# Cross-attention on eight cores: three zero matmuls at the start cut from 512 columns to 18

**Profile.** One profiled execution on the slowest core, in us unless ns is written; L12 is line 12 of the kernel. 1 busy time (PEld: TensorE's weight loads), 2 busy tenths in 40 slices (PEclk: granted clock), 3 DMA queues, 4 the chain that ended last, 5 costly groups with the idle time before them and its releaser, 6 DMA issues.

```text
span 252.6 us, 4932 instructions; the slowest of 8 cores (251.1 to 252.6 us)
## 1 busy us (share of the span) xinstructions
PE 244.8 (97%) x1646; PEld 186.9 (74%) x1646; DVE 153.6 (61%) x332; ACT 157.0 (62%) x748; POOL 96.1 (38%) x143
## 2 busy tenths in 40 slices
PE   7999999999999999989999999999999999999984
PEld 2999789987869666666867768676786777668653
DVE  1684624566787595582957747565477567677315
ACT  3575858679868686665847658364585587467200
POOL 2000069345655241534426355161552453363200
PEclk9988888888888888888888888888999999999999
DMA  6999970563519757265464644535276365456325
GB/s 157 313 323 310 370 237 1 126 140 81 144 26 266 194 154 241 53 210 164 134 190 139 168 135 151 142 116 127 83 175 159 107 189 125 131 153 176 116 94 208
DMA packets 17721, 41.24 MB, mean 163 GB/s; under 512 B 2592, under 2 KB 3360, under 8 KB 17696
## 3 DMA queue, kind: packets, MB, share of 16 engines
q1 hardware_dynamic: 13952, 29.52, 41.7%
q0 software_dynamic: 3232, 10.49, 13.8%
q10 hardware_dynamic: 512, 0.92, 1.1%
HBM read 18.96 MB, written 5.24 MB: 96 GB/s over the span
## 4 chain that ended last, share of the span: by engine, by line
PE 80%; DMA 10%; DVE 5%; ACT 3%; issue 1%; SPq 1%; ACTq 0%
PE bank L690 28%; PE bank L734 25%; PE bank L706 9%; PE bank L721 9%; PE bank L659 8%; DMA chunks_raw<-qx 4%; DMA chunks_raw<-kc 4%; DMA probs_t<-turned 2%; DVE x_raw L573 1%; ACT probs L456 1%; DVE neg_max L537 1%; ACT wq_split L415 1%; DVE x_split L532 1%; SPq L308 1%; ACT x_split L442 0%
## 5 line engine op out<-in xcount | busy, mean ns | idle before, releaser
L456 ACT ACTIVATE probs<-bank,neg_max 128x77 f32<-128x77 f32 x320 | 99.5, 356 | 24.0 <-DVE neg_max L537 24.0
L370 POOL TENSOR_TENSOR probs<-probs,rsum 128x308 f32<-128x308 f32 x80 | 60.4, 755 | 109.7 <-DVE rsum L543 109.3
L690 PE MATMUL bank<-x_split,wq_split 128*128 128x512 f32 x300 | 82.6, 432 | 2.0 <-DVE x_split L532 1.9
L456 ACT ACTIVATION_READ_ACCUMULATOR probs<-bank,neg_max 128x1 f32 x320 | 75.6, 236 | 0.0
L690 PEld LDWEIGHTS bank<-x_split,wq_split 128*128 128x128 f32 x300 | 62.0, 213 | 18.1 <-DVE x_split L532 2.6
L734 PE MATMUL bank<-o_t,wo_split 128*128 128x512 f32 x300 | 75.2, 407 | 0.0
L551 DVE STREAM_TRANSPOSE turned<-probs 128x384 f32<-128x384 f32 x80 | 55.4, 697 | 27.4 <-POOL probs L370 27.4
L734 PEld LDWEIGHTS bank<-o_t,wo_split 128*128 128x128 f32 x300 | 59.1, 199 | 14.1 <-issue 1.7
L537 DVE TENSOR_REDUCE neg_max<-bank 128x4 f32<-128x308 f32 x80 | 32.7, 472 | 33.3 <-PE bank L706 33.3
L472 ACT ACTIVATE o_t<-bank 128x512 fp32r<-128x512 f32 x20 | 12.0, 609 | 41.4 <-PE bank L721 41.4
L706 PEld LDWEIGHTS bank<-keys,queries 32*128 32x128 f32 x640 | 22.1, 207 | 15.9 <-issue 14.6
(11 more groups left out here) (33 smaller groups left out, 119.7 us busy)
## 6 DMA issues: line engine op xcount, KB each, us to landing
probs_t<-turned SPq DMA_DIRECT2D x78, 192.0 KB, 3.3
tile_out<-x POOLq DMA_DIRECT2D x15, 256.0 KB, 3.4
out<-tile_out POOLq DMA_DIRECT2D x15, 256.0 KB, 2.4
chunks_raw<-kc SPq DMA_DIRECT2D x8, 474.0 KB, 8.2
chunks_raw<-qx SPq DMA_DIRECT2D x5, 576.0 KB, 9.7
x_raw<-x POOLq DMA_DIRECT2D x10, 256.0 KB, 3.4
wo_raw<-wo SPq DMA_DIRECT2D x5, 320.0 KB, 4.1
v_raw_a<-wva SPq DMA_DIRECT2D x4, 384.0 KB, 10.8
```

What stands on the lines that cost most here:

```text
L370: nc.gpsimd.tensor_tensor(tiles_of(h), tiles_of(h), rsum[:, n % 2, h, :].unsqueeze(2).to_broadcast([P, QT, N_TXT]), ALU.mult).then_inc(pro ...
L456: last = nc.scalar.activation(tiles_of(h)[:, t, :], bank(h)[:, t * N_TXT:(t + 1) * N_TXT], ACT.Exp, bias=neg_max[:, n % 2, h, t:t + 1], ac ...
L690: last = nc.tensor.matmul(bank_of("Q", n), wq_s[:, w, c, g * P:(g + 1) * P], x_s[:, b % 2, a, c, :], start=c == 0 and i == 0, stop=c == CC ...
```

**Old kernel.**

| | us |
|---|---|
| median of 3 runs | 254.08 (253.36 to 254.1) |
| profiled execution | 254.36 |
| its span on the slowest core | 252.6 |
| spans of the 8 cores | 251.1 to 252.6 |
| TensorE busy | 244.8 (97%) |
| ScalarE, VectorE, GpSimd busy | 157.0, 153.6, 96.1 |

**Task.**

```python
q = heads(x @ wq)                       # x: 32 x 512 x 640, 20 heads of 32
k, v = heads(ctx @ wk), heads(ctx @ wv) # ctx: 32 x 77 x 1024
p = softmax(q k^T / sqrt(32))
out = merge(p v) @ wo + bias + x
```

**Change tried.** The three matmuls on zeros keep their place, their wait, their weights and their banks, but each now has 18 moving columns (312 to 329 of the tile and of the bank) in place of 512.

```diff
+VALUE_COLUMNS = TOKP - NP + ROWS      # 312 - 78 + 96 = 330; TOKP = 312
@@
                 pe.wait_ge(warm, 1)
                 for i in V_BANK:
-                    nc.tensor.matmul(bank(i), queries_t[:, 0, 0:P], queries_t[:, 0, :], start=True, stop=True)
+                    nc.tensor.matmul(bank(i)[:, TOKP:VALUE_COLUMNS], queries_t[:, 0, 0:P],
+                                     queries_t[:, 0, TOKP:VALUE_COLUMNS], start=True, stop=True)
                 pe.wait_ge(ctx_pads_clear, 1)
```

**Estimate beforehand.** TensorE was taken to bound the start and nearly all after. Slow keys cost 2.8 us, less 0.8 us from the full clock and 0.2 us of slack: 1.8 us more, 255.8 us, 254.3 to 257.0 in 8 of 10 cases.

**Outcome.** The edit saved 6.2% of the run time.

The comparison gives 0.938 of the time before (95% interval 0.936 to 0.940), about 238 us in place of 253.8 us. The ratio is that of the four fastest of the changed kernel's 20 executions (237.0 to 239.6 us). Two more took 241.3 and 241.4 us. In the other 14 one or two pairs of cores still had the low clock that every core has in the profile before, and these took 253.8 to 259.0 us. The median of all 20 is 254.16 us, against 253.82 us for the kernel before, so the gain is that of six executions in twenty.

What follows compares the result with a forecast made beforehand.

Steps and rivals of the forecast that it cites:

- TensorE bounds the start, the warm-up sets no end, and there is 0.2 us of slack: At the start: keys run 19.57 us without gap, queries wait 0.20 us for x, first keys wait for data until 6.40 us.
- The keys run slowly until about 11.9 us: First keys: without the warm-up work, 5.5 us of slow matmuls, about 260 ns each, run from 6.4 to 11.9 us.
- A cost of 1.8 us: Keys: 18 matmuls behind cost 2.8 us, less 0.8 us from the full granted clock and 0.2 us of slack.
- The granted clock falls again behind the rise: In the keys: the full granted clock lasts about 4.2 us behind the later rise too, giving back 0.8 us.
- The other side: Beyond the keys: fall to 0.82 delayed by 15 us, worth 2.7 us, ending near 253.1 us; faster by over 0.3%: 0.09.

**Why the prediction was wrong.**

The forecast was 1.8 us more, 255.8 us, 254.3 to 257.0 us in 8 of 10 cases, with 0.70 for slower by over 0.3%. Measured were about 238 us where no pair of cores had its clock reduced, a ratio of 0.938, and 253.8 to 259.0 us, with a median of 254.3 us, where one or two pairs had.

**The main cause.** The kernel is as slow as its slowest pair of cores, and a pair is slow when its granted clock falls to 0.81 some 4 to 11 us behind the start of the keys and stays there until about 175 us; such a pair is called struck, the others spared. With the long warm-up this struck at least one pair in nearly every execution (57 of 140 pairs in 35 executions, 32 of them with at least one; the profiled one had all four pairs), and the time was mostly 253 to 254 us. With the short one it struck 21 of 100 pairs in 25 executions, and 11 of them had none and took 237.0 to 241.4 us. In one execution of the changed kernel the cores of the struck pairs ended at 251.3 to 252.9 us, the others at 233.8 to 235.4 us. The kernel with the long warm-up took 237.8 to 241.7 us in the three executions in which no pair was struck: the warm-up itself is worth next to nothing either way, and the whole gain of 6% is the clock. What the change did is to make the fall rarer: on the one chip where both kernels were counted side by side, 0 of 20 pairs against 16 of 36.

**TensorE bounds the start, the warm-up sets no end, and there is 0.2 us of slack.** Right as a description, on the core that it was read from. The first key started at 5.6 to 6.5 us with the long warm-up and at 5.3 to 7.4 us with the short one; the keys took 18.9 to 20.0 us and 19.3 to 20.6 us. The queries found a wait of 0.2 to 0.5 us for x on four of the eight cores before and on three after, and none on the others.

**The keys run slowly until about 11.9 us.** With next to no warm-up the slow start at 1.2 GHz was to fall on the first keys. The mechanism was right, the size a little too large: TensorE rose to 2.4 GHz between 8.7 and 11.8 us on the eight cores, 3.0 to 6.1 us behind its first key, where 5.5 us was predicted for all.

**A cost of 1.8 us.** This was the price of the deficit, the matmuls that the slow start leaves the keys behind, less what the full clock after the later rise and the slack give back. Too large. On four cores at 0.81 in both profiles the span grew from a mean of 251.6 to 252.0 us, 0.4 us. One term was misread: the 130 ns of a fast key came from 8 in a window of 1 us, which counts those that lie across its edges, while in the trace the keys started 143 ns apart. So 34 and not 39 had started by 11.9 us in the kernel before, the deficit was 13 and not 18, and the same sum gives about 1.4 us. The rest of the difference is that on these four cores the slow part lasted 3.0 to 4.4 us and not 5.5 us, and that the full clock lasted 5.3 to 7.2 us behind the later rise, where 4.2 us was assumed, and gave more of the deficit back.

**The granted clock falls again behind the rise.** This is the step that failed. The prediction took the fall to 0.82 (the mean of its window; the level is 0.81), which all cores showed in the one profile at hand, for a fixed follower of the rise. It is an event that a pair of cores meets or not. It was worth more than all that was summed up: from 16 to 174 us a struck core did 1088 matmuls and a spared one 1210. Compared matmul by matmul, the struck core was 0.9 us ahead of the spared one when its clock fell and 17.4 us behind when it came back.

**The other side.** That the fall might be put off, by 15 us, worth 2.7 us, was named as the strongest way to a faster kernel; faster by over 0.3% had a chance of 0.09 in all. The direction was the right one, the mechanism was not: on the struck cores of the changed kernel the fall came some 5 us later (15.7 to 16.3 us in place of 10.6 to 11.6 us), on the spared ones it did not come at all, and the gain was six times as large.

The Trainium skill, in "TensorE: Matmul & The Clock Gate", section "Part 1: The HAM clock gate (the "warmup" mystery)", under "Seeing it yourself", states that a peak-current limiter takes a die to 13/16 of the clock once three of its cores run dense matmuls, holds that while the load lasts, and is not set off by all-zero operands. The level agrees (0.8125 is shown as 0.81). No fall was seen while TensorE worked on zeros, for up to 11.6 us, but none was seen in a warm-up on real data either, so that is no test. The rest differs here, and the measurement decides: pairs of cores fell, not dies; the clock came back near 175 us with 75 us of dense matmuls to go; and eight cores ran dense matmuls at 1.00 for some 225 us.

**What sets off the fall is not settled.** Shown against: the amount of warm-up work (ten matmuls on zeros in place of three: 1 pair of 16, beside 14 of 28 with three on the same chip); a step from zeros to real data at full clock (keys behind a late warm-up, from 9.4 us on: 0 of 16, and 0 of 16 with real data in the warm-up); waits for chunks at full clock as a condition (six struck cores had none). An early start of fast keys alone is made less likely, not excluded: with five matmuls on zeros and fast keys from 7.1 to 8.4 us 1 of 20 was struck, beside 16 of 36 with three and fast keys from 5.6 to 7.5 us, while the changed kernel, with fast keys only from 8.7 to 11.8 us, had 21 of 80. What fits best is that the rise of TensorE's clock and the first real work should not fall together: in the runs with fast work of half a microsecond or more ahead of the keys on nearly every core (29 of the 32 profiled) 2 of 68 pairs were struck, with the rise within about a microsecond of the first key 57 of 140, with the rise in the midst of the keys 21 of 100. With the kernel moved about 6 us later as a whole it was 4 of 20, and with 0.7 to 3.0 us of idle time ahead of the keys 7 of 56; these two decide nothing. That is a reading of the counts, not a cause shown, and the counts of one kernel vary from set to set: the changed kernel had 21 of 80 struck in one and 0 of 20 in another.

**What to carry to other kernels.**

Look at the granted clock of every core before summing matmuls: where all cores sit at 0.81 from one early moment to one late moment, ask what happened at that moment, since its loss (17 us here) is more than all idle time of TensorE in the profile before (7.8 of 252.6 us). Treat such a fall as an event with a chance, not as a constant of the kernel, and look at several executions: on eight cores the time is that of the unluckiest pair. A warm-up is best judged by what it does to that chance; a few matmuls more (five in place of three: 1 of 20 pairs struck, 239.8 us) served about as well as next to none (0 of 20, 239.5 us, on the same chip).

**What the runs showed of the hardware that was not expected.**

The reduced clock belongs to pairs of neighbouring cores (0 and 1, 2 and 3, and so on): in every execution on record both of a pair had it or neither. In the profiles it lasted 158.6 to 163.7 us, and equally long on both cores of a pair (160.0 us on cores 2 and 3 of the changed kernel, 158.6 us on 4 and 5). Counted from each core's own first instruction, its beginning and its end differ by 0.2 us within a pair, so both cores most likely change at the same moment. At 0.81 a core does 305 matmuls in 40 us where one at 1.00 does 351, so 0.87 of the work; in the keys the distance between matmuls went from 143 to 160 ns. And the clock can fall to half in the middle of a kernel: on core 4 of the run with ten matmuls on zeros, behind 4 us with TensorE 1.06 us busy, it stood at 0.50 for 6 us, with 18 matmuls in that time; the four cores with such a fall in that execution ended 3 to 5 us behind the slowest of the others.
